# Moving the loads of the output work away from the key and bias loads, and its product six steps behind them

**Trace summary.** The page is one execution under the profiler, slowest core; times in us unless marked ns, Lnnn a source line. Parts: engine busy times, 40 slices in busy tenths (PEclk is TensorE's granted clock), DMA queues, the critical chain, the costliest instruction groups (busy, mean ns, idle before and its releaser), DMA issues. The chain is left out here.

```text
span 1943.6 us, 35368 instructions
## 1 busy us (share of the span) xinstructions
PE 1751.0 (90%) x11140; PEld 1045.3 (54%) x11141; DVE 1307.7 (67%) x2675; ACT 1233.5 (63%) x1260; POOL 619.1 (32%) x715
## 2 busy tenths in 40 slices
PE   4788979999599988999995999989929999999997
PEld 1333433343233333433432333358729999999997
DVE  6467758888487866878774878744456666666664
ACT  1167969999598977989895999933513333333332
POOL 0744243234325243452241212017532222222222
PEclk8778989999799998999897999999959999999998
DMA  4698685676635258786566373054147777777763
GB/s 159 192 201 175 161 156 133 150 120 151 145 59 121 85 121 186 175 164 157 134 124 123 60 180 83 17 156 145 70 159 208 197 193 208 193 194 205 195 194 88
DMA packets 183563, 288.50 MB, mean 148 GB/s; under 512 B 20832, under 2 KB 114144, under 8 KB 181280
## 3 DMA queue, kind: packets, MB, share of 16 engines
q1 hardware_dynamic: 168096, 264.92, 53.9%
q0 software_dynamic: 13440, 17.97, 5.5%
q10 hardware_dynamic: 1920, 4.23, 0.6%
HBM read 218.09 MB, written 68.96 MB: 148 GB/s over the span
## 5 line engine op out<-in xcount | busy, mean ns | idle before, releaser
L1203 DVE SCALAR_TENSOR_TENSOR probs<-probs,scal,bil_ps 128x512 f32<-128x512 f32 (+1 forms) x1152 | 789.5, 714 | 317.3 <-PE bil_ps L1045 267.4
L1124 ACT ACTIVATE probs<-probs 128x2048 f32<-128x2048 f32 (+1 forms) x288 | 522.6, 1815 | 151.9 <-DVE probs L1203 151.0
L1117 ACT ACTIVATE probs<-raw_ps 128x2048 f32<-128x2048 f32 (+1 forms) x288 | 509.4, 1769 | 36.8 <-PE raw_ps L1027 27.8
L1045 PE MATMUL bil_ps<-u_mv,w_st 50*128 50x512 f32 (+3 forms) x1280 | 468.1, 458 | 17.6 <-DVE probs L1203 13.6
L1045 PEld LDWEIGHTS bil_ps<-u_mv,w_st 50*128 50x128 f32 x1280 | 200.7, 190 | 505.0 <-DVE probs L1203 410.5
L1925 ACT ACTIVATE rows_sb<-fc_ps,b 128x128 f32<-128x128 f32 x576 | 161.0, 369 | 345.0 <-DVE hid_lo L1957 304.5
L1064 PE MATMUL o_ps<-probs,v_sb 128*32 128x512 f32 (+3 forms) x2560 | 305.3, 559 | 69.3 <-POOL probs L883 55.1
L1027 PE MATMUL raw_ps<-q_mv,k_st 64*128 64x512 f32 (+3 forms) x1280 | 273.9, 399 | 10.3 <-ACT probs L1117 7.9
L1881 PE MATMUL fc_ps<-modrow,rows_sb 128*128 128x128 f32 x2304 | 271.4, 276 | 0.0
L1881 PEld LDWEIGHTS fc_ps<-modrow,rows_sb 128*128 128x128 f32 x2304 | 265.4, 193 | 0.0
L1854 POOL DMA_INDIRECT out<-modrow,token x72 | 125.3, 1741 | 379.5 <-DVE modrow L1990 362.4
(11 more groups left out here) (233 smaller groups left out, 1540.6 us busy)
## 6 DMA issues: line engine op xcount, KB each, us to landing
rows_sb<-in_w SPq DMA_DIRECT2D x72, 1024.0 KB, 4.9
q_mv<-q_split SPq DMA_DIRECT2D x128, 128.0 KB, 7.6
k_st<-k_split SPq DMA_DIRECT2D x48, 256.0 KB, 8.6
rows<-x_rows SPq DMA_DIRECT2D x72, 130.0 KB, 2.1
v_rows<-rows_sb SPq DMA_DIRECT2D x8, 1024.0 KB, 7.4
o_t<-o_sb SPq DMA_DIRECT2D x32, 256.0 KB, 8.1
k_st<-k_split SPq DMA_DIRECT2D x16, 512.0 KB, 9.6
v_sb<-v_rows SPq DMA_DIRECT2D x8, 1024.0 KB, 13.5
```

The costliest lines, as they stand in the source:

```text
L1045: mm = pe.matmul(bil_ps[:, hd % 2, column:column + width], codes(kt)[row:row + BIAS_ROWS, :], u_mv[row:row + BIAS_ROWS, p, hd // 2, query: ...
L1117: act.activation(probs[:, s % NBUF, :, first:BLK], raw_ps[:, :, first:BLK], ACT.Tanh).then_inc(tanh_ready, 1)
L1124: act.activation(scores, scores, ACT.Exp).then_inc(exp_ready, 1)
L1203: dve.scalar_tensor_tensor(scores, scores, scal[:, ALPHA:ALPHA + 1], bil_ps[:, hd % 2, first:BLK], ALU.mult, ALU.add).then_inc(sum_ready, 1)
```

**Timings so far.**

| what | value |
|---|---|
| median of 3 runs | 1952.14 us (1948.52 to 1958.5) |
| profiled execution | 1945.34 us, span 1943.6 us |
| TensorE busy | 1751.0 us (90% of the span) |
| VectorE, ScalarE, GpSimd busy | 1307.7, 1233.5, 619.1 us |
| DMA | 288.50 MB, mean 148 GB/s |
| mean granted TensorE clock | 0.937 |

**Task.**

```python
raw = einsum('bhid,bhjd->bhij', q, k)
scores = alpha * tanh(raw / beta) + lam * hamming[:, None] + lat      # two bilinear terms of codes
scores = where(causal, scores, -inf)
out = einsum('bhij,bhjd->bhid', softmax(scores), v)                   # numerators / denominators
x = x + ga * (out @ out_w.T)
h = layernorm(x) * (1 + cb) + sb                                      # then router and experts
```

**Change tried.** The start of the output work of a block is no longer tied to the end of the last block's output work, but to the store of its inverses; the inversion comes four steps behind the load of the denominators (before: three) and the store of the inverses two steps behind that (before: one). The load of numerators, inverses and x is moved to the next step that is not among four around a key load, and no earlier than three steps behind the issue of the previous block's h2 store. The product stands six steps behind the load (before: two). The output weights are loaded at the step of the output load (before: of the denominators).

```diff
+EARLY_OUT, LANDING = 14, 6
...
+NEAR_KEYS = {LAST[it] - PE_LEAD + d for it in range(len(ITERS)) for d in range(-1, 3)}
...
-opens = 0
+inverted = loadable = 0
+
+
+def clear_of(step, taken):
+
+    while step in taken:
+        step += 1
+    return step
+
+
 for i in OUTS:
     last = LAST[i * NG + NG - 1]
-    a = max(last + (15 if i == NBLK - 1 else 4 if i else 14), opens)
-    DEN_AT[a], RECIP_AT[a + 3], INV_AT[a + 4], OUT_LOAD_AT[a + 6], SHARE_AT[a + 8] = i, i, i, i, i
-    step = a + 10
+    a = max(last + (EARLY_OUT if i == 0 else 5), inverted + 1)
+    DEN_AT[a], RECIP_AT[a + 4] = i, i
+    inverted = a + 6
+    INV_AT[inverted] = i
+    load = clear_of(max(inverted + 2, loadable + 3), NEAR_KEYS)
+    OUT_LOAD_AT[load], SHARE_AT[load + LANDING] = i, i
+    step = load + LANDING + 2
...
     for part in range(NORM_PARTS):
-        while step in DIAG:
-            step += 1
+        step = clear_of(step, DIAG)
         LN_AT[step] = (i, part)
         step += 1
     H2_AT[step + 2] = i
-    opens = step
+    loadable = step + 2
...
                 if s in DEN_AT:
                     load_den(DEN_AT[s])
-                    if DEN_AT[s] % NBLK == 0:
-                        load_gate_weights(DEN_AT[s])
                 if s in INV_AT:
                     store_inverse(INV_AT[s])
                 if s in OUT_LOAD_AT:
+                    if OUT_LOAD_AT[s] % NBLK == 0:
+                        load_gate_weights(OUT_LOAD_AT[s])
                     load_output(OUT_LOAD_AT[s])
```

**Predicted.** The prediction took TensorE to set the pace through the attention stage, apart from two idle holes. Gains of 40, 6 and 10 us less 4 us took 1952 to 1900 us, range 1884 to 1926.

**After the run.** The edit saved 3.2% of the run time.

| | before | after |
|---|---|---|
| median | 1950.33 us (1944.79 to 1958.5, 4 runs) | 1886.35 us (1886.17 to 1892.71, 4 runs) |
| profiled execution | 1945.34 us, span 1943.6 us | 1886.52 us, span 1884.8 us |
| TensorE busy | 1751.0 us | 1742.2 us |
| mean granted TensorE clock | 0.937 | 0.950 |

The ratio of after to before is 0.9677, with a 95% interval of 0.9636 to 0.9717.

A forecast was written before the change was run, and what follows sets the result against it.

The forecast's parts named there:

- The holes and who makes them: At 510 to 520 and 1040 to 1050 us, GpSimd's wait for inverse sums delays the causal mask; closing both gives 40 us.
- Why the data is late: Output loads of blocks 2 and 5 are issued right behind a 2.5 MB key load, their products only two steps later.
- The data should then be there, the mask comes in time: With loads at steps 98 and 227 and products at 104 and 233, both holes of about 20 us close.
- The half clock: TensorE's clock at 0.50 while it comes back costs about 3 us a hole, 6 us for both.
- The smaller waits: Other mask waits and 5.0 us of product waits mostly go where blocks 0, 1, 3, 6 get four more steps: 10 us.
- The price of the later work: The denser later work was put against the gains at 4 us.
- the later h2 of block 6: Its load for the router moves to step 283 of 288; if the router is held: 1970 us, chance of slower 0.03.
- the earlier denominators: At step 160, behind a key and bias load, they stall VectorE: with the held router 1970 us, chance of slower 0.03.
- The sum: For the whole kernel, 1952 us less 52 gives 1900 us.

**Why the prediction was right, and where it was not.**

**The main cause.** The 64 us came mostly from two holes, in which TensorE waited 20.6 and 19.5 us and the other engines came to a stand with it. In each, GpSimd waited over 21 us for the inverse sums of a block before it multiplied the numerators, and a causal mask that TensorE needed at once stood behind that product in GpSimd's program. With load and product of one block put back to where they were, the kernel took 1914.39 us and TensorE waited 20.0 us for that mask; with the load back but the product one step later, behind the last mask of the iteration, it took 1892.84 us, though GpSimd waited 20.44 us as before. The kernel after itself took 1886.35 us, where 1900 us was forecast. What closes the hole is the order of product and mask.

**The holes and who makes them: right.** The prediction took them from the idle windows and from GpSimd's wait of 21.55 us, and put them at 40 us. The two waits of 20.6 and 19.5 us are both gone from the profile after, which is 40.1 us. The trace and the Trainium skill agree here: "PSUM — Partial Sum Buffer", section "Engine vs sequencer instructions", says that GpSimd's queue is strictly first in, first out, and in the run with load and product of block 2 put back the third mask came at 515.87 us, right behind the product of 513.32 us.

**Why the data is late: right.** The prediction laid it to the key load issued just ahead of the output load. With the output load of one block ahead of the keys, its first transfer landed 4.0 us after its issue, against 15.8 us with the load right behind them (15.7 and 16.0 us at the two holes of the kernel before), and the product had no wait, even in its old place in front of the mask; the kernel took 1890.65 us. The Trainium skill's page "DMA: Bandwidth & Descriptors", section "Queues, rings and completion order", says that each DMA engine takes the descriptors of SyncE's ring in order; that fits.

**"The data should then be there, the mask comes in time": the first half of this step failed.** In the kernel after, with the loads three steps further on and the products six steps behind them, GpSimd still waits 3.56 us for the inverses of block 2, 25.41 us for those of block 5 and 24.61 us for those of block 6. There are two reasons.

The steps behind the key and bias loads are not clear of them in time. SyncE issued the rows of x of block 2 only 8.2 us after the first transfer of the key load, and they took 17.3 us to land, no less than the 15.7 us of the kernel before; those of block 6 took 18.2 us. The view of their tile in the kernel after, for block 2:

```profile
L739 SPq DMA_DIRECT2D x_o<-in_x x1: 1019/1019/1019, 489.6 to 489.6; - x1
...
DMA to landing us min/median/max: 17.3/17.3/17.3
```

And steps are no measure of time on GpSimd: with no mask and no other work in between, it goes from one step to the next without waiting. It came to the product of block 5 at 994.2 us, while SyncE issued the inverses' load only at 1009.0 us: the output load first waits for the last block's h2 store, and the change puts that store at step 224, right behind a key load, where SyncE waited 11.8 us for its landing. SyncE in the kernel after, and its wait:

```profile
990.77 0.43 SPq L754 DMA_DIRECT2D h_rows<-qk_lo  x1
...
1006.63 0.40 SPq L739 DMA_DIRECT2D x_o<-in_x  x1
...
1009.04 1.19 SPq L745 DMA_DIRECT2D qk_lo<-inv_rows  x2
```

```profile
SPq L564 <- DMA h_rows<-qk_lo: 11.8, 1, 11.8
```

This one load did meet a clear queue (its rows of x landed after 4.8 us); what it waits for did not. The mask comes in time because the product now stands behind the three masks of the iteration, and the next is 48 us away. The forecast was saved by an effect that it did not name, which is luck. Of the two halves of the change, the moved load gave nothing measurable at block 2: with that load alone put back the kernel took 1889.43 us, in the same range as the other edits of block 2 that had no hole (1892.84 and 1890.65 us).

**The half clock: right in kind, its size not shown exactly.** Six microseconds were forecast; TensorE's busy time fell by 8.8 us with the same number of matmuls. With load and product of block 2 put back, the windows of the hole and of the 10 us after it stand at a clock of 0.50, that is at 1.2 GHz. How much of the 8.8 us belongs to the two holes stays open: half of the 3.44 and 5.43 us that TensorE worked at 0.50 right behind them is 4.4 us, an estimate from the windows of the kernel before, and among the kernel after and the three edits of block 2 without a hole the busy time differs by 3.7 us (1741.5 to 1745.2 us).

**The smaller waits: 10 forecast, 11.1 gone.** A mask wait of 6.1 us between 200 and 300 us, which belongs to block 0, and the 5.0 us of waits for the product are gone. For block 0 it is the four more steps that were named: in the kernel after its product stands behind the masks and finds its data there. With every product two steps behind its load again, it waited 9.51 us in front of masks, a mask wait of 6.5 us came back and the kernel took 1896.0 us. The waits for the product did not come back in that run, in which the projections stay at their later steps. A mask wait of 4.0 us between 100 and 200 us is new, but all waits of TensorE in that stretch are 12.5 us before and 12.7 after. Two mask waits of 3.9 and 4.7 us stay in both kernels. At the first of them it is the splitting of the codes, 542.04 to 550.82 us in the kernel after, that stands in front of a mask.

**The price of the later work: 4 forecast, 2.4 found.** Ahead of the first and behind the last weighted values the kernel after is 2.4 us longer (1.2 us each). The waits on the router's first rows of tokens are the same in both (2.7 and 2.5 us), so the later h2 of block 6 did not hold the router; nor did the earlier denominators stall VectorE to any size: TensorE's waits on it went from 13.2 to 14.7 us.

**The sum.** The terms as measured are 40.1, 8.8 and 11.1, less 2.4, together 57.6, against a fall of 58.8 us in span; 52 was forecast. The rest of the distance between 1900 and 1886.35 us lies in the start: the forecast began at 1952 us, and the profiled execution of before took 1945.34 us, 6.8 us less than the median of 1952.14 us known then.

What stays open: the experiments put back block 2 alone (and the products of all blocks). That the load's place is without effect at block 5 too was not tried; that its hole closed by the order of product and mask is read from the trace of the kernel after. The earlier denominators and the later load of the output weights were not put back alone.

**What to carry to other kernels.**

On an engine with one program in order, ask of each wait what stands behind it, not how long it is: a wait of 20.44 us behind the last mask cost nothing, and a wait of 20.99 us in front of it cost 21.6 us between the medians of the two kernels, 1914.39 and 1892.84 us. Put work that waits for a transfer right behind the last urgent piece of a burst, not a number of steps behind the transfer; steps count as time only on an engine that is held to them. Nor does a later step in a table make a load clear of another: here SyncE came to it before the queue was empty, and 17.3 us passed until the data landed. A trace of the same wait before and after a change tells which of the two happened: the wait went, or its victim did.

**What the runs showed of the hardware.**

The same 512 KB transfer of the rows of x landed 4.0 us after its issue with nothing large ahead of it and 15.8 us after it right behind a 2.5 MB key load, so that its place in the list of SyncE was worth some 12 us; three steps further on, behind the bias loads too and 8.2 us after the first transfer of the keys, nothing was won (17.3 us). In this kernel an engine that is busy 32% of the span (GpSimd) held up one that is busy 90% (TensorE). Behind its two long holes TensorE worked at half its clock for 3.44 and 5.43 us within the first windows of 10 us.
